# Masks of the conv passes written a second time into PSUM, and plain passes with a batch of lag

### What is the reference?

```python
# L0, 3 times: rows times a weight per edge, summed by destination
agg = segment_sum(norm[:, None] * out[row], col)
# L1, 6 times: a 32x32 matrix per edge, made from the edge's 128 hidden values
eh  = relu(e_feat @ en1_w.T + en1_b)                  # once
w_e = (eh @ en2_w.T + en2_b).reshape(-1, 32, 32)
msg = einsum('ei,eio->eo', out[src], w_e)
agg = segment_sum(msg, dst) + conv_bias               # then a GRU cell
# L2 and L3, once each: rows summed by destination (L3 with a 0/1 weight per edge)
agg = segment_sum(h[src], dst)
```

### What was edited?

In conv passes VectorE compares twice: once into the SBUF mask, which TensorE still reads, and once into `mask_ps`, in a PSUM bank. The two multiplications that make `spread` read `mask_ps` instead of the SBUF mask. The bank comes from the grouped product, which had two and now has one, so `group` waits for the copy of the pair just before it. In plain passes the projection and the store of a batch are issued after the sums of the next batch.

```diff
+                        V.tensor_tensor(m.mask_ps[h], meta(n, 0).unsqueeze(2).broadcast_to([P, TC, WN]),
+                                        m.node1[:, :].unsqueeze(1).broadcast_to([P, TC, WN]),
+                                        ALU.is_equal).then_inc(twinned, 1)
-                        dve.wait_ge(masked, n + 1)
+                        dve.wait_ge(twinned, n + 1)
...
-                                m.mask[h][:, tiles, :].unsqueeze(2).broadcast_to([P, TS, D, WN]),
+                                m.mask_ps[h][:, tiles, :].unsqueeze(2).broadcast_to([P, TS, D, WN]),
                                 ALU.mult).then_inc(made, 1)
...
-                pe.wait_ge(pj_sb, n)
-                out = m.ps_pj[h // 2]
+                pe.wait_ge(pj_sb, n + 3)
+                out = m.ps_pj
...
-                for i in peeled(pe, BODIES):
-                    for h in range(L):
-                        sum_rows(i, i * L + h, h)
-                        project(i, i * L + h, h)
+                skewed(pe, (sum_rows, 0), (project, 1))
...
-                nc.scalar.activation(m.pj[h // 2], m.ps_pj[h // 2], copy).then_inc(pj_sb, 2)
+                nc.scalar.activation(m.pj[h // 2], m.ps_pj, copy).then_inc(pj_sb, 2)
...
-                for i in peeled(act, BODIES):
-                    for h in range(L):
-                        copy_sums(i, i * L + h, h)
-                        store(i, i * L + h, h)
+                skewed(act, (copy_sums, 0), (store, 1))
...
-        m.ps_pj = [banks_p[:, h, 0:2 * TC * WN] for h in range(2)]
+        m.ps_pj = banks_p[:, 0, 0:2 * TC * WN]
+        m.mask_ps = [banks_p[:, 1, h * TC * WN:(h + 1) * TC * WN].rearrange("p (t n) -> p t n", n=WN) for h in range(L)]
```

More of the change, by code:

```diff
@@ L577, in edge_pass @@
                "eh_a", "eh_b", "eh_c", "eh_d", "st_a", "st_b", "st_c", "st_d", "masked", "made", "summed",
-               "g_done", "g_sb", "s_sb", "grouped", "pj_sb", "folded", "out_sb", "held_sp", "held_pool") as (
+               "g_done", "g_sb", "s_sb", "grouped", "pj_sb", "folded", "out_sb", "held_sp", "held_pool", "twinned") as (
             block, *sems):
@@ L581, in edge_pass @@
         masked, made, summed, g_done, g_sb, s_sb, grouped, pj_sb, folded, out_sb, held_sp, held_pool = sems[16:28]
+        twinned = sems[28]
         def skewed(eng, *steps):
```

### What does the profiler show before the change?

How to read it: one execution, slowest core, us unless ns; L and a number is a source line. 1 busy time by engine, 2 the same in 40 slices (tenths; PEclk the granted TensorE clock), 3 DMA queues, 4 the chain that set the end, 5 groups by cost and what they waited for, 6 DMA issues and landing times. The chain is left out here.

```text
span 40011.1 us, 465905 instructions
## 1 busy us (share of the span) xinstructions
PE 20640.2 (52%) x139128; PEld 10019.5 (25%) x139128; DVE 10306.4 (26%) x14422; ACT 10058.5 (25%) x27640; POOL 26473.7 (66%) x23430
## 2 busy tenths in 40 slices
PE   5554001001003888788788878878887886001001
PEld 3332000000001333333333333333333333000000
DVE  7653000000001333333333333333333332000000
ACT  0013000000001444344344434434443443000000
POOL 6852665665665777677677767767776775665665
PEclk8777555555556999899899999989998998555555
DMA  2123013013014224222422322242232224014013
GB/s 59 23 72 120 13 13 16 13 13 16 13 13 27 50 50 50 47 50 51 47 49 51 49 47 50 50 47 50 50 49 47 51 50 39 13 13 16 13 13 16
DMA packets 2058079, 1520.36 MB, mean 38 GB/s; under 512 B 1419487, under 2 KB 1801927, under 8 KB 2054464
## 3 DMA queue, kind: packets, MB, share of 16 engines
q0 software_dynamic: 749568, 390.42, 15.1%
q1 hardware_dynamic: 878380, 953.21, 8.4%
q10 hardware_dynamic: 430032, 175.29, 1.6%
HBM read 1250.48 MB, written 253.52 MB: 38 GB/s over the span
## 5 line engine op out<-in xcount | busy, mean ns | idle before, releaser
L610 POOL DMA_INDIRECT sb_xs<-node_rows,sb_idx x21824 | 24487.1, 1122 | 12680.0 <-issue 6456.6
L699 PE MATMUL banks<-sb_spread,sb_eh_sb 128*128 128x512 f32 x23808 | 12480.6, 666 | 3635.4 <-ACT sb_g L762 2156.2
L662 DVE TENSOR_TENSOR sb_spread<-sb_xs,sb_mask 128x2048 f32<-128x2048 f32 x2976 | 6824.1, 2295 | 13023.5 <-PE banks L699 10317.5
L762 ACT ACTIVATE sb_g<-banks 128x512 f32<-128x512 f32 x11904 | 6692.1, 600 | 4490.2 <-PE banks L699 3491.3
L699 PEld LDWEIGHTS banks<-sb_spread,sb_eh_sb 128*128 128x128 f32 x23808 | 4610.1, 207 | 10316.5 <-issue 6518.0
L756 ACT ACTIVATE sb_s<-banks_s 32x32 f32<-32x32 f32 x10912 | 2056.0, 188 | 15532.4 <-remote 11130.4
L730 PE MATMUL banks_s<-sb_fold,sb_s 128*128 128x32 f32 x1984 | 625.7, 409 | 10065.9 <-ACT sb_s L756 7374.2
L647 DVE TENSOR_TENSOR sb_mask<-sb_meta_t,sb_node 128x128 f32<-128x128 f32 x2728 | 784.8, 288 | 13759.5 <-remote 9309.4
L730 PEld LDWEIGHTS banks_s<-sb_fold,sb_s 128*128 128x128 f32 x1984 | 497.1, 311 | 10167.2 <-issue 9986.9
L712 PE MATMUL banks_p<-sb_g,sb_en 128*32 128x256 f32 x47616 | 2864.0, 381 | 58.8 <-issue 39.4
L271 POOL DMA_INDIRECT slots<-sb_rows,sb_slot_u x1600 | 1985.9, 1241 | 699.2 <-issue 695.3
(11 more groups left out here) (182 smaller groups left out, 9432.6 us busy)
## 6 DMA issues: line engine op xcount, KB each, us to landing
sb_eh_sb<-eh SPq DMA_DIRECT2D x1488, 512.0 KB
sb_xs<-node_rows,sb_idx POOLq DMA_INDIRECT x21824
eh<-sb_eh_sb ACTq DMA_DIRECT2D x248, 512.0 KB, 3.3
sb_idx<-sb_src_t SPq DMA_DIRECT2D x2728, 4.0 KB
parts<-sb_part ACTq DMA_DIRECT2D x2728, 16.0 KB
sb_g<-parts SPq DMA_DIRECT2D x44, 992.0 KB
slots<-sb_zeros SPq DMA_DIRECT2D x16, 2294.0 KB, 45.8
sb_rowin<-slots SPq DMA_DIRECT2D x248, 148.0 KB, 3.3
```

The costliest lines, as they stand in the source:

```text
L610: nc.gpsimd.indirect_dma_start(m.xs[h][:, t * D:(t + 1) * D], None, m.node_dram, bass.IndirectOffsetOnAxis(ap=m.idx[h][:, t:t + 1], axis=0 ...
L662: V.tensor_tensor(m.spread[q], m.xs[h].rearrange("s (t i) -> s t i", i=D)[:, tiles, :].unsqueeze(3) .broadcast_to([P, TS, D, WN]), m.mask[ ...
L699: mm(m.ps_g[:, t % 4, :], m.eh[h][:, t * K:(t + 1) * K], m.spread[t // TS][:, t % TS, :, :], start=True, stop=True).then_inc(g_done, 1)
L762: nc.scalar.activation(m.g[h // 2][:, :, (h % 2) * TC + t, :], m.ps_g[:, t % 4, :].rearrange("k (i n) -> k i n", n=WN), copy).then_inc(g_s ...
```

### How fast was the old version?

| what | value |
|---|---|
| time, median of 3 | 40038.24 us |
| the profiled execution's own time | 40012.91 us |
| its span | 40011.1 us |
| GpSimd busy | 26473.7 us (66%), 23430 instructions |
| TensorE busy, matmuls | 20640.2 us (52%) |
| TensorE busy, weight loads | 10019.5 us (25%) |
| VectorE busy | 10306.4 us (26%) |
| ScalarE busy | 10058.5 us (25%) |
| DMA queue of the gathers (software) | 749568 packets, 390.42 MB, 15.1% of 16 engines |

### Faster or slower?

New time over old: 1.0213, so slower.

The changed kernel takes 40889.86 us (median of 8 runs, 40830.65 to 40988.91), the kernel before 40056.72 us (8 runs): a ratio of 1.0213, 95% interval 1.02 to 1.0225, so it is 833 us slower.

A forecast was written before the change was run, and what follows sets the result against it. GpSimd set the pace; unblocked it would need 10.0 us per conv batch, but TensorE's work and copy waits made it 11.3. Saving 1.8 us over 1488 batches, 2.7 ms, gave 37,250 us, 8 in 10 between 36,200 and 38,600.

The forecast's parts named there:

- a PSUM operand ends the block of GpSimd: Conv passes: with the mask in PSUM the spread has one SBUF operand, so GpSimd's gathers no longer stand still during it.
- 2.8 had been predicted: Conv passes: GpSimd's issue time lost to VectorE's spreads, 8 x 0.345 = 2.8 us per batch, on the path.
- a conv batch then takes 11.3 us: Conv passes: 11.3 us per batch rather than GpSimd's 10.0, because of TensorE; 1.8 us saved per batch.
- the 9.9 us a batch: Conv passes: busy time of TensorE's two large groups alone, 300.7 us of 400, or 9.9 us per batch.
- 1.7 us of waits for ScalarE's copies: Conv passes: the first large TensorE group waited 50.5 us of 400 for ScalarE's copies, 1.7 us per batch.
- The rival named in the prediction: Conv: block stays, second mask and single bank add 0.2 us per batch, giving 40,330 us; any slower result had chance 0.05.
- 0.1 ms had been counted for the lag: Plain passes: the lag frees TensorE from waiting for copies, a wait seemingly due to late gathers; 0.1 ms counted.

### Why was the prediction wrong?

- **That a PSUM operand ends the block of GpSimd: right.** The mean issue of a gather fell from 1266 to 945 ns between 14000 and 16000 us, 2.57 us a batch (2.8 had been predicted). The Trainium skill, page "SBUF — State Buffer", section "SBUF: two separate sides", names two SBUF inputs as one of the conditions of that lock; the trace agrees.
- **That a conv batch then takes 11.3 us, because TensorE keeps its old times: wrong, and this is the step that failed.** The prediction took TensorE's two large groups, the outer products and the grouped product (the matmuls with `en2`, once in two batches), at the 9.9 us a batch that they were busy before, plus 1.7 us of waits for ScalarE's copies, as if TensorE's speed did not depend on GpSimd. The main cause of the slower time is that TensorE's issue slows once GpSimd has issued gathers for some microseconds without a break. VectorE's block of GpSimd had made such a break just where the grouped product starts. With the block gone the grouped product went from 3.93 to 8.24 us, 1.94 to 4.29 us a batch, with "issue" as nearly the only named wait; the two groups together took 8.95 + 4.29 = 13.24 us a batch with their waits, a batch went from 13.57 to 14.12 us, and GpSimd spent its free time waiting for TensorE's sums and for index loads.
- **What shows that cause.** With both spreads reading the SBUF mask again and the rest of the change kept, the product took 3.92 us and the kernel 40082.87 us, against 40020.5 us of the kernel before beside it. With only the second spread of a batch reading SBUF, so that GpSimd is stopped beside the product, it took 4.20 us; with only the first, an equal stop elsewhere, 6.69 us. With the whole change but half of the gathers left out it took 4.64 us, and a batch 10.1 us. And in the kernel before, 13 of the 744 products have no spread beside them: six without gathers took 3.66 us each, seven with gathers running on took 9.31 us on average. The kernel before thus already showed the cost of an unbroken run of gathers, in the places where the block was absent.
- **The 11.3 us was also no full sum.** 9.9 and 1.7 make 11.6. In the 400 us from which these were read, TensorE was busy 319.88 us in all, 10.5 us a batch, when its small matmuls are counted, and its outer products stood idle another 26.7 us for "issue", 0.9 us a batch, which the sum put at nothing. 10.5, 1.7 and 0.9 make 13.1 us, the whole batch as it was: TensorE was full there as well as GpSimd, and no wait of its outer products was put down to a gather.
- **The outer products gained, which the prediction had not counted.** They fell from 10.88 to 8.95 us a batch with their waits. The grouped product outweighed it: -1.93 + 2.35 us on TensorE.
- **Sparing the grouped product alone does not give the 11.3 us either.** With GpSimd stopped during the second spread only, that product took 4.20 us, yet the kernel took 39975.2 us, 0.1% below the one before: the outer products went back to 10.68 us a batch, with gaps during 14 unbroken gathers. The 10.1 us a batch came only with half of the gathers.
- **The rival named in the prediction (the block stays, and the second mask and the single bank cost 0.2 us a batch) did not happen.** The block ended, and second mask, single bank and lag together cost 0.17% where both spreads read the SBUF mask again.
- **Plain passes: 0.1 ms had been counted for the lag, and nothing came:** 686 gathers after against 685 before in 1000 us.

What stays open is what within a gather slows TensorE's issue: GpSimd's making of descriptors, the small transfers, their completions, or something that these delay. The 512 KB loads of the hidden values are not needed for it: without them, in one run on another chip, the product still took 7.22 us. Nor is it the loading of instructions, as far as the trace records that: none of its packets falls between 14000 and 16000 us of the changed kernel. Whether gathers spaced evenly, at the full number, would leave TensorE without gaps was not tried.

### What carries over to other kernels?

Here the block of one engine gave another the time that it needed. Before such a block is removed, look at which instruction-dense stretch of another engine lies under it, and read how long that stretch takes in the few places where the block is absent (in the kernel before, seven such grouped products took 7.78 to 12.39 us instead of 3.66). Where GpSimd's gathers set the pace here, fewer of them helped (10.1 us a batch with half of them), faster ones did not.

### What did the runs show of the hardware?

- While GpSimd issued indirect DMAs one behind the other (0.94 us each, 0.30 us between them), TensorE's weight loads came out as slowly as one in 0.73 us, where the 64 matmuls of a product take 3.66 us together undisturbed. The slow stretch shown above ended 1.64 us after the last issue of that run of gathers.
- The slowing did not come with the first gather. Take the products of the changed kernel at 3.66 us after their start, where GpSimd was then issuing, and sort them by how long it had done so without idling more than 0.6 us: after less than 2 us, 13 products took 3.66 us each; after 6 to 8 us, 407 products took 9.24 us on average.
- A VectorE product of 128x2048 float32 elements takes the same time with one operand in PSUM (2288 ns) as with both in SBUF (2294 ns), and stopped GpSimd only in the second case (gathers of 945 against 1266 ns on average).
- The plain passes show long idle times between a matmul's record and its reader as well. In the changed kernel's timeline TensorE's sums are recorded from 37493.14 us on for 0.42 us, and ScalarE's copy and VectorE's next mask start 3.7 and 3.8 us after that start, nearly together, while GpSimd issues:
```profile
37493.14 0.42 PE L691 MATMUL banks_s<-sb_mask,sb_xs 128*32 128x16 f32 x16 [12.01 <-DMA sb_xs<-node_rows,sb_idx]
...
37496.49 0.95 POOL L611 DMA_INDIRECT sb_xs<-node_rows,sb_idx  x1 [0.30 <-issue]
37496.80 0.82 ACT L757 ACTIVATE sb_s<-banks_s 32x32 f32<-32x32 f32 x4 [13.11 <-DMA sb_rows<-edge_attr]
37496.92 0.29 DVE L648 TENSOR_TENSOR sb_mask<-sb_meta_t,sb_node 128x128 f32<-128x128 f32 x1 [13.94 <-DMA sb_rows<-edge_attr]
```
The releaser named there, a load that was issued only in the first 2.7 ms, is a wrong guess of the profile; by the kernel's code the two wait for the semaphore of those sums. What delays them is not shown.
